# Windowed attention in halves, with GpSimd weighing the second pair of heads, and a new issue order

**Trace summary.** The page is one execution under the profiler, slowest core; times in us unless marked ns, Lnnn a source line. Parts: engine busy times, 40 slices in busy tenths (PEclk is TensorE's granted clock), DMA queues, the critical chain, the costliest instruction groups (busy, mean ns, idle before and its releaser), DMA issues.

```text
span 300.6 us, 11251 instructions; the slowest of 8 cores (292.5 to 300.6 us)
## 1 busy us (share of the span) xinstructions
PE 242.7 (81%) x4876; PEld 152.5 (51%) x4880; DVE 205.8 (68%) x416; ACT 182.2 (61%) x352; POOL 135.3 (45%) x114
## 2 busy tenths in 40 slices
PE   5868977978896986788869797795987988868895
PEld 1635431446863563544646555464454664526763
DVE  1497538986668759587696785953758868587524
ACT  2455536784485686576765766764567675793264
POOL 4330576997017705908439181490451808190000
PEclk9575599998597899997999989996699999995799
DMA  5995000002400211024220502215022000400000
GB/s 141 343 323 187 2 1 2 1 5 88 126 2 4 70 17 63 2 53 161 74 75 9 207 2 74 77 8 206 0 75 76 2 4 2 133 17 2 4 2 13
DMA packets 14096, 19.95 MB, mean 66 GB/s; under 512 B 1696, under 2 KB 10464, under 8 KB 13920
## 3 DMA queue, kind: packets, MB, share of 16 engines
q1 hardware_dynamic: 13760, 19.07, 20.3%
q10 hardware_dynamic: 288, 0.17, 0.2%
HBM read 19.14 MB, written 0.10 MB: 64 GB/s over the span
## 4 chain that ended last, share of the span: by engine, by line
PE 44%; issue 18%; DVE 14%; POOL 13%; ACT 10%; DMA 2%; DVEq 0%; POOLq 0%; ACTq 0%
PE ps L733 9%; POOL by_cos L562 6%; PE ps L823 5%; PE ps L859 5%; PE ps L801 5%; PE ps L750 4%; POOL by_sin L571 4%; PE ps L774 3%; DVE xmax L1143 3%; ACT qkT L1034 2%; PE ps L667 2%; ACT L1076 2%; DMA in_a<-pack_a 2%; PE ps L877 2%; PE ps L766 1%
## 5 line engine op out<-in xcount | busy, mean ns | idle before, releaser
L562 POOL TENSOR_TENSOR by_cos<-raw,rot_cos 128x512 f32<-128x512 f32 x41 | 52.2, 1282 | 105.0 <-ACT raw L995 104.9
L733 PE MATMUL ps<-w_qkv,xs 128*32 128x512 f32 (+1 forms) x656 | 69.6, 540 | 12.7 <-DVE xs L1347 6.8
L571 POOL TENSOR_TENSOR by_sin<-by_sin,by_cos 128x512 f32<-128x512 f32 x41 | 52.0, 1282 | 5.3 <-DVE by_sin L1259 3.5
L995 ACT COPY raw<-ps 128x512 f32<-128x512 f32 x41 | 23.9, 584 | 24.1 <-PE ps L733 24.0
L733 PEld LDWEIGHTS ps<-w_qkv,xs 128*32 128x32 f32 x656 | 18.1, 114 | 38.4 <-issue 22.6
L1259 DVE TENSOR_TENSOR by_sin<-ps,rot_sin 128x512 f32<-128x512 f32 x41 | 27.5, 681 | 10.8 <-ACT raw L995 10.2
L1034 ACT COPY qkT<-ps 128x512 f32<-128x512 f32 x41 | 23.3, 586 | 17.2 <-PE ps L750 17.1
L1268 DVE SCALAR_TENSOR_TENSOR by_sin<-ps,by_sin 128x512 f32<-128x512 f32 x41 | 26.8, 686 | 7.0 <-ACT ps L1024 4.5
L750 PE MATMUL ps<-in_a,by_sin 128*128 128x128 f32 x164 | 26.4, 298 | 6.0 <-DVE by_sin L1268 4.5
L801 PEld LDWEIGHTS ps<-raw,v_row 32*64 32x64 f32 x1664 | 20.7, 150 | 18.5 <-DVE raw L1303 16.6
L801 PE MATMUL ps<-raw,v_row 32*64 32x64 f32 (+1 forms) x1664 | 22.4, 250 | 9.0 <-DVE raw L1303 7.7
(11 more groups left out here) (125 smaller groups left out, 385.2 us busy)
## 6 DMA issues: line engine op xcount, KB each, us to landing
w_qkv<-Wqkv SPq DMA_DIRECT2D x18, 512.0 KB, 6.3
w_o<-Wo SPq DMA_DIRECT2D x6, 512.0 KB, 3.9
in_c<-pack_c SPq DMA_DIRECT2D x1, 2048.0 KB, 14.6
w<-W SPq DMA_DIRECT2D x6, 341.0 KB, 3.1
w<-W SPq DMA_DIRECT2D x6, 192.0 KB, 4.0
in_w<-pack_w SPq DMA_DIRECT2D x1, 384.0 KB, 8.2
in_a<-pack_a SPq DMA_DIRECT2D x1, 320.0 KB, 5.0
in_w<-pack_w SPq DMA_DIRECT2D x1, 256.0 KB, 7.3
```

Of the source, the lines that this page charges most:

```text
L562: nc.gpsimd.tensor_tensor(by_cos[:, slot].rearrange("p (k h d) -> p k h d", k=2, d=HDIM), raw[:, slot].rearrange("p (k h d) -> p k h d", k ...
L571: nc.gpsimd.tensor_tensor(by_sin[:, slot], by_sin[:, slot], by_cos[:, slot], ALU.add).then_inc(rot_done.sem, 1)
L733: mm = nc.tensor.matmul(ps[WIN * q:WIN * q + WIN, FILL[n % 2], width * i:width * i + width], xs[:, WIN * slot:WIN * slot + WIN], weights[: ...
```

**Old kernel.**

| | before |
|---|---|
| device time, median of 3 (lowest to highest) | 303.62 us (302.88 to 306.53) |
| span of the profiled execution, slowest core (all cores) | 300.6 us (292.5 to 300.6) |
| granted TensorE clock of that core | 0.881 of full speed |
| PE busy | 242.7 us, 81% |
| DVE busy | 205.8 us, 68% |
| ACT busy | 182.2 us, 61% |
| POOL busy | 135.3 us, 45% |
| chain that ended last | PE 44%, issue 18%, DVE 14%, POOL 13%, ACT 10%, DMA 2% |

**Computes.**

```python
x = x + tanh(g_xattn[0]) * cross_attention(layernorm(x), ctx)
h = layernorm(x)
for i in range(6):                                   # DEPTH
    # 16 heads of 64, windows of 32 tokens; shift_tokens delays the upper 64 channels by one token
    q, k, v = split(shift_tokens(h) @ Wqkv[i])
    q, k = rotary(l2norm(q) * qs[i]), rotary(l2norm(k) * ks[i])
    sim = where(mask, -big, einsum(q, [k_prev_window, k_window]) * 8)
    h = (softmax(sim) @ [v_prev_window, v_window]) @ Wo[i] + h
    t = layernorm(shift_tokens(h)) * g[i] + b[i]
    a, gate = split(t @ W1[i] + b1[i])
    h = (a * gelu(gate)) @ W2[i] + b2[i] + h
return x + tanh(g_ffn[0]) * h
```

**Patch.**

- `scores` runs in two parts: all slots but the last, then the last one. Which bank `turn_qk` writes is chosen so that the last slot is turned in `TURN`. 
- `probs` is laid out by pair of heads first. `sums` runs once for each half, `values` and `turn_probs` once for each pair, `copy_attT` once for each two banks, and `out_project` waits for the two copies in turn.
- `weigh` on VectorE covers the first pair only. The second pair is multiplied on GpSimd in a new stage `weigh_high`, from a second reciprocal that lies in SBUF.
- `new_x` on VectorE covers channels 0 to 63. For channels 64 to 127 a matmul adds `xs1` in PSUM ahead of `down`, and a new stage `high_x` on ScalarE adds the bias and writes `xs`.
- The one-column matmuls of `SPACERS` move from behind `down` to in front of it, and their numbers change.
- All instants of `STARTS` and `WHEN` are new, and so is the order on each engine.

```diff
-SPACERS = dict(zip(SEQUENCE, [0, 0, 0, 0, 27, 12, 23, 27, 6, 30, 0, 0, 0]))
+SPACERS = dict(zip(SEQUENCE, [2, 0, 0, 2, 0, 40, 6, 0, 11, 24, 1, 5, 2]))
...
-BY_BANK = ["shift", "exponents"]
+BY_HALF = ["scores", "shift", "exponents", "sums", "turn_probs", "values", "copy_attT"]
...
+STARTS = {(0, 0): 0.2, (0, 1): 2.675, (0, 2): 5.621, (1, 1): 31.398, (1, 2): 59.584, (2, 1): 76.033, (2, 2): 95.671,
+          (3, 1): 112.076, (3, 2): 128.239, (4, 1): 142.578, (4, 2): 159.534, (5, 1): 177.273, (5, 2): 189.716}
...
+        rinv_high = sb("rinv_high", [P, 2, 8])
...
-            return TURN if part % 2 else ATT[SET[at]][0]
+            return ATT[SET[at]][0] if (len(FILLED[at]) - part) % 2 == 0 else TURN
+
+        def pair_rows(at, pair):
+
+            width = 4 * WIN * len(ASKED[at])
+            return probs(at)[:, width * pair:width * pair + width].rearrange("p (r k) -> p r k", k=2 * WIN)
+
+        def rinv_count(at):
+
+            return 2 * sum(odd for _, _, odd in ORDER["sums"][:PLACE["sums"][at, 1] + 1])
+
+        def halves_of(at):
+
+            return [(0, 1), (2, 3)] if ATT[SET[at]][0] < DOWN else [(2, 3), (0, 1)]
+
+        def by_pair(a, n):
+
+            return a.rearrange("p (a odd r k) -> p a odd r k", a=2, odd=2, r=n)
...
+            def weigh_high(at, _):
+
+                pool.wait_ge(rinv_done.sem, rinv_count(at) - 1)
+                half = pair_rows(at, 1)
+                nc.gpsimd.tensor_tensor(half, half, head_rows(rinv_high[:, SET[at], 0:2 * len(ASKED[at])], 2 * WIN), ALU.mult)\
+                    .then_inc(weighed_high.sem, 1)
+
+            run({"weigh_high": weigh_high, "tables": tables, "cosines": cosines, "rotate": rotate})
...
-            def scores(at, _):
+            def scores(at, late):
 
                 layer, g = at
                 slots, banks = ASKED[at], ATT[SET[at]]
-                n, width = len(slots), 2 * WIN * len(slots)
-                wait(pe, qkT_out, at)
-                if (layer, g - 1) in FILLED:
-                    wait(pe, qkT_out, (layer, g - 1))
-                if layer == 0:
-                    pe.wait_ge(mask_built, 1)
-                    pe.wait_ge(zeroed, 2)
-                hidden_keys = window_mask[:, slots[0]:slots[0] + n].rearrange("p (o w) k -> p o (w k)", o=1)
-                for odd in range(2):
-                    nc.tensor.matmul(ps[:, banks[odd], 0:2 * width], ident_bf[:], hidden_keys.to_broadcast([P, 2, width]),
-                                     start=True, stop=False, skip_group_check=True)
-                for w, slot in enumerate(slots):
+                n, width, filled = len(slots), 2 * WIN * len(slots), len(FILLED[at])
+                wait(pe, qkT_out, at, filled - 1 if late else filled - 2)
+                if not late:
+                    wait(pe, qk_done, at)
+                    if (layer, g - 1) in FILLED:
+                        wait(pe, qkT_out, (layer, g - 1))
+                    if layer == 0:
+                        pe.wait_ge(mask_built, 1)
+                        pe.wait_ge(zeroed, 2)
+                    hidden_keys = window_mask[:, slots[0]:slots[0] + n].rearrange("p (o w) k -> p o (w k)", o=1)
+                    for odd in range(2):
+                        nc.tensor.matmul(ps[:, banks[odd], 0:2 * width], ident_bf[:], hidden_keys.to_broadcast([P, 2, width]),
+                                         start=True, stop=False, skip_group_check=True)
+                for w, slot in list(enumerate(slots))[n - 1 if late else 0:n if late else n - 1]:
...
-            def values(at, _):
+            def values(at, pair):
 
                 layer, g = at
                 slots, banks = ASKED[at], BANKS[SET[at]]
                 first, last, n = slots[0], slots[-1], len(slots)
-                turned = probsT(at).rearrange("p (odd a m) -> p odd a m", odd=2, a=2)
-                wait(pe, pT_done, at)
-                wait(pe, v_copied, at)
-                if (layer, g - 1) in FILLED:
-                    wait(pe, v_copied, (layer, g - 1))
-                wait_users(DOWN, ORDER["values"][PLACE["values"][at, 0]])
-                wait_users(TURN, ORDER["values"][PLACE["values"][at, 0]])
-                for pair in range(2):
-                    for slot in range(first - 1, last + 1):
-                        lo, hi = max(slot, first) - first, min(slot + 1, last) - first
-                        keys = WIN * (2 * (slot - first) + 1) if slot >= first else 0
-                        n_cols = WIN * (hi - lo + 1)
-                        col = WIN * n * pair + WIN * lo
-                        for q in range(QUARTERS):
-                            rows = slice(WIN * q, WIN * q + WIN)
-                            for odd in range(2):
-                                d = HDIM * (2 * pair + odd)
-                                mm = nc.tensor.matmul(ps[HDIM * odd:HDIM * odd + HDIM, banks[q], col:col + n_cols],
-                                                      v_row[rows, slot + 1, d:d + HDIM],
-                                                      turned[rows, odd, pair, keys:keys + n_cols],
-                                                      start=(pair == 0 and slot < first), stop=True, skip_group_check=True,
-                                                      tile_position=(WIN * q, HDIM * odd))
+                turned = probsT(at).rearrange("p (a odd m) -> p a odd m", odd=2, a=2)
+                if pair == 0:
+                    wait(pe, v_copied, at)
+                    if (layer, g - 1) in FILLED:
+                        wait(pe, v_copied, (layer, g - 1))
+                    wait_users(DOWN, ORDER["values"][PLACE["values"][at, 0]])
+                    wait_users(TURN, ORDER["values"][PLACE["values"][at, 0]])
+                wait(pe, pT_done, at, pair)
+                for slot in range(first - 1, last + 1):
+                    lo, hi = max(slot, first) - first, min(slot + 1, last) - first
+                    keys = WIN * (2 * (slot - first) + 1) if slot >= first else 0
+                    n_cols = WIN * (hi - lo + 1)
+                    col = WIN * n * pair + WIN * lo
+                    for q in range(QUARTERS):
+                        rows = slice(WIN * q, WIN * q + WIN)
+                        for odd in range(2):
+                            d = HDIM * (2 * pair + odd)
+                            mm = nc.tensor.matmul(ps[HDIM * odd:HDIM * odd + HDIM, banks[q], col:col + n_cols],
+                                                  v_row[rows, slot + 1, d:d + HDIM],
+                                                  turned[rows, pair, odd, keys:keys + n_cols],
+                                                  start=(pair == 0 and slot < first), stop=True, skip_group_check=True,
+                                                  tile_position=(WIN * q, HDIM * odd))
...
+                y = ps[:, ATT[SET[at]][0], T_Y:T_Y + n]
                 last_layer_zeros("out_project", at)
                 pe.wait_ge(out_loaded, 16 * (at[0] + 1))
-                wait(pe, attT_out, at)
-                for a in range(2 * QUARTERS):
-                    for c in range(0, P, HALF):
-                        mm = nc.tensor.matmul(ps[c:c + HALF, ATT[SET[at]][0], T_Y:T_Y + n], w_o[:, a, c:c + HALF],
-                                              attT(at)[:, n * a:n * a + n], start=(a == 0), stop=(a == 2 * QUARTERS - 1),
-                                              skip_group_check=True, tile_position=(0, c))
+                for i in range(2):
+                    wait(pe, attT_out, at, i)
+                    for q in halves_of(at)[i]:
+                        for a in (2 * q, 2 * q + 1):
+                            first, last = i == 0 and a == 2 * halves_of(at)[0][0], i == 1 and a == 2 * halves_of(at)[1][1] + 1
+                            for c in range(0, P, HALF):
+                                mm = nc.tensor.matmul(y[c:c + HALF], w_o[:, a, c:c + HALF], attT(at)[:, n * a:n * a + n],
+                                                      start=first, stop=last, skip_group_check=True,
+                                                      tile_position=(0, c))
...
+                for _ in range(SPACERS[at]):
+                    nc.tensor.matmul(ps[0:1, DOWN, 0:1], still[:, 0:1], still[:, 0:1], start=True, stop=True)
+                nc.tensor.matmul(ps[HALF:P, DOWN, 0:n], ident[HALF:P, HALF:P], xs1[HALF:P, lo + 1:lo + n + 1], start=True, stop=False,
+                                 skip_group_check=True, tile_position=(HALF, HALF))
                 for j, (f0, fs) in enumerate(CHUNKS):
                     wait(pe, hid_done, at, j)
                     for c in range(0, P, HALF):
                         mm = nc.tensor.matmul(ps[c:c + HALF, DOWN, 0:n], w_2[0:fs, j, c:c + HALF], hidden[0:fs, SET[at], j, 0:n],
-                                              start=(j == 0), stop=(j == NCH - 1), skip_group_check=True, tile_position=(0, c))
```

(135 more changed lines are left out.)

173 lines of the change are left out of this document (86 added, 87 removed), and 35 rows, old and new, of the table WHEN.

**Estimate beforehand.** The prediction took the latency loop from a group's fill to its new xs as the bound, with no engine full. 7.5 groups times 2.8 us, 21 us, came off 303.6, giving 283 us, range 274 to 294.

**Outcome.** The edit saved 2.7% of the run time.

| | before | after |
|---|---|---|
| device time, median (lowest to highest), 4 runs each | 305.07 us (302.88 to 312.55) | 295.13 us (293.87 to 296.53) |
| ratio, 95% interval | | 0.973 (0.967 to 0.979) |
| span of the profiled execution, slowest core | 300.6 us | 294.4 us |
| granted TensorE clock of that core | 0.881 | 0.901 |

What follows compares the result with a forecast made beforehand.

Steps and rivals of the forecast that it cites:

- The time from a group's fill to its new x sets the period of a layer: Order of layers: a group's QKV fill waits for the xs of the layer before, a latency loop with the neighbouring group interleaved.
- 2.8 us shorter tails in each group: Softmax tail through output projection: overlapping halves save 3.4 us, a second reciprocal and semaphore steps give back about 0.6.
- The VectorE terms: Whole-group sum, weighing and transpose on VectorE: halves take about 0.5 us less on each of the three.
- The terms on TensorE and ScalarE: Halves overlapping the next stage: 0.8 us less on values, 0.4 on the copy, 0.7 on the output projection.
- 7.5 groups' worth of that reach the end: Whole kernel: about 7.5 of the 13 groups count, at 2.8 us each, 21 us.
- GpSimd's half nearly hides: Weighing 384 elements on GpSimd, about 0.96 us, as long as VectorE's own weighing and first transpose, if GpSimd is free.
- The strongest way to the other side, GpSimd in order with 2.5 us in each group: New weighing waits behind rotary pieces, blocking VectorE's second transpose: near 306 us; within 2% 0.09, slower by over 2% 0.04.
- A lower clock: TensorE's clock falling in the new gaps would take back some of the gain; no size or separate chance given.
- Some tenths for early scores and the shared new_x: Early scores and new_x shared between engines: some tenths of a us more.

**Why the gain came, and why it was less than half of the forecast.**

**Main cause.** Each engine works through a fixed list in which two groups of windows interleave, and the new stages and the new lists only paid together. "New stages" are the halved scores, sums, transposes, values and copies, the weighing on GpSimd and the shared new x; "new order" is the new list of each engine. Against the kernel before, the new stages in the old order had ratio 1.009 (306.3 us), the old stages in the new order 1.048 (317.0 us), and both together 0.973 (295.1 us). Layer 0 shows it in small: its last group wrote its new x at 113.4 us before, at 113.0 with the new stages alone, at 113.6 with the new order alone and at 109.2 with both. The gain stayed at 8 us in place of the forecast 21 because a group's softmax tail got 1.1 us shorter and not 2.8, and because little of that passed through the later layers. Of the profiled gain of 5.5 us (the last new x at 286.3 us in place of 291.8), about 4 were there at the end of layer 0, and the rest came in the five layers behind it. TensorE's idle time in front of the attention values fell from 9.0 to 2.2 us, and that in front of the QKV fills rose from 12.7 to 19.7 us.

Point by point:

- *The time from a group's fill to its new x sets the period of a layer.* This held as far as it goes: from layer 2 on, in both kernels, ScalarE reads a group's first fill 1 to 3 us after the same group of the layer before wrote its new x (207.0 to 208.4 us before, 199.8 to 201.1 us after, for the middle groups of layers 3 and 4). But the life of a group is also made of waits for the neighbour, and the sum had no term for them.
- *2.8 us shorter tails in each group.* This step failed first. From the end of the exponents to the start of `add_x1`, the sum behind the output projection, a group took 9.3 us and now takes 8.2 (92.8 and 82.1 us over the ten groups of layers 1 to 5): 1.1 us. The VectorE terms were near: I had counted 0.5 us less on each of the sum, the weighing and the transpose, and with 0.6 us back for the second reciprocal that leaves 0.9; the two parts fell by 4.7 and 4.4 us over ten groups, which is 0.9 us a group. The terms on TensorE and ScalarE (0.8 for the values, 0.4 for the copy, 0.7 for the projection) were the mis-sized ones: from the end of the transposes to `add_x1` the ten groups took 55.3 us and now take 53.7, 0.16 us a group (0.2 to 0.3 when taken core by core) where 1.9 were counted. With values and projection undivided again the kernel's ratio was 0.978 against 0.973 with halves, which is 1.6 us and within the noise of the two, where 0.8 and 0.7 us in 7.5 groups gave 11. The chain of waits before had shown an 8-matmul fill of 1.0 us between the values and the projection: TensorE had other work there, and a half that is ready early can wait behind it.
- *7.5 groups' worth of that reach the end.* This step failed too, and no row stood behind the 7.5. The tails of ten groups got 10.7 us shorter, yet the five layers got only 0.4 us shorter (1.4 when taken core by core). The rotary part, from a group's first copy of its QKV product to its last unit-norm product, grew by 9.9 us over ten groups (103.5 to 113.4) and `down` came 3.8 us later behind its inputs. With the old stages in the new order the rotary part was 120.5 us, with the new stages in the old order 105.8, which puts most of that growth on the order and not on GpSimd's new stage. The order seems to pay for early tails with late fronts.
- *GpSimd's half nearly hides.* It did: 13 pieces of 0.83 us, and with the second pair weighed on VectorE the ratio was 0.994, 6 us more than with GpSimd. Part of that is the form of that run, with both operands in SBUF (some 4 us of VectorE's time beside GpSimd's pieces).
- *The strongest way to the other side, GpSimd in order with 2.5 us in each group.* It did not come. GpSimd stood waiting for the reciprocals in 9 of 13 groups, 49.8 us in all, and over ten groups the new piece began 0.8 us in sum after them. So it did not wait behind the rotary pieces, which were not back to back either: in the kernel before GpSimd sat idle for 64.9 us in front of 21 of them. Its own wait does stand in front of the cosine pieces behind it (their delay after their input rose from 11 to 21 us over ten groups), but weighing on VectorE, which removes that wait, was slower. The 306 us named for this way also did not follow from its numbers: 13 times 2.5 is 32.5 us, and 283 plus that is 315.
- *A lower clock.* TensorE's time at half clock behind 55 us was 27 us in the mean of the cores before and 26 after, so the clock explains nothing of the missing gain. With the new order alone it was 43 us, and its matmuls were busy about 4 us longer, so the clock is a part of that run's 14 us and not the whole.
- *Some tenths for early scores and the shared new x.* Early scores gave nothing clear of noise (ratio 0.973 without them). The shared new x gave about 4 us by the ratio 0.987 without it, more than the tenths that were counted, but its four executions without it spread over 5 us. Halved sums and transposes gave about 3 (ratio 0.984 without), within the noise of the two.

What stays open: the differences of the single steps in the new order (6, 4, 3, 1.6 and 0 us) add up to 15 of the 23 us between the old and the new stages there. The rest was not traced to a stage. The bank that the last slot's keys are turned in and the new numbers of one-column matmuls were not tried alone. Nor was an order made for the old stages, so how much of the 8 us a better order alone could bring is not known.

**What to carry to other kernels.**

Before a stage is cut in halves to overlap, look in the trace at what its consumer's engine does while it waits. Here TensorE's idle time that the turned weights ended was 7.7 us in all, the sum of the halves forecast 21 us, and the kernel gained 8; that such idle time is a ceiling is not shown by one kernel. In a schedule with fixed lists, stages and order are one change: each without the other was slower than neither, in the one form that was tried of each. An early piece in front of the neighbour's ready stage, in nine groups, cost 3% here, so read the neighbours in every list that a new piece enters. And when two executions are compared at a mark inside them, check that the same work is done there: the first take of layer 1 showed the order alone 3.6 us ahead, the end of layer 0 showed it 0.2 us behind.

**What the runs showed of the hardware.**

- VectorE's multiply with both operands in SBUF took 0.55 us alone and 1.65 us when it met a GpSimd multiply of 1.26 us, which ran its usual time; with one operand in PSUM it took 0.56 us, also while a GpSimd multiply ran. The Trainium skill, page "SBUF — State Buffer", section "SBUF: two separate sides", says that a VectorE instruction with two SBUF inputs and a GpSimd instruction that reads SBUF hold the shared ports one at a time, the later one waiting for the whole of the other. By that rule, the trace agrees: the instruction started 0.03 us behind GpSimd's and ended 0.42 us behind its end, near its own 0.55 us.
- GpSimd's multiply by one factor for each 64 elements took 0.83 us for 384 elements (0.61 and 1.04 us for 256 and 512, the extremes in that line's view), where by the rotary pieces (1.28 us for 512) I had counted 0.96. VectorE took 0.55 us for the same 384, so GpSimd is slower by 1.5 times here. The Trainium skill, page "GPSIMD Engine Reference", section "Elementwise — side-by-side cycle accounting", measures 1.96 times on 2048 elements; no run here has that size.
